# Second attention: where the projections of the next batch's first query and key stand among the heads

## The edit

For batches 1 to 3 the first query's projection moves from turn -4 (the scores of the thirteenth head of the batch before), place A, to turn -3 (the fourteenth head), place A. The first key's projection moves from turn -3, place A, to turn -3, place C. Nothing else is edited; the order of the jobs in the two PSUM banks, and the places where the other engines serve them, follow from the table.

```diff
-        QK = [((-4, "A"), (-3, "A")), ((0, "A"), (1, "C")), ((3, "A"), (3, "C")), ((8, "A"), (8, "C"))]
+        QK = [((-3, "A"), (-3, "C")), ((0, "A"), (1, "C")), ((3, "A"), (3, "C")), ((8, "A"), (8, "C"))]
         V = [(-2, "A"), (-1, "A"), (0, "C"), (1, "A")]
```

## The computation

```python
qkv = x @ w_qkv                                  # x: (4, 512, 512), w_qkv: (512, 1536)
qkv = qkv.reshape(b, s, 3, HEADS, HEAD_DIM)      # 16 heads of 32
q, k, v = (qkv[:, :, 0], qkv[:, :, 1], qkv[:, :, 2])
scores = jnp.einsum('bqhd,bkhd->bhqk', q / scale, k)
scores = jnp.where(causal_mask[None, None], scores, NEG)
attn = jax.nn.softmax(scores, axis=-1)
out = jnp.einsum('bhqk,bkhd->bqhd', attn, v).reshape(b, s, HIDDEN)
return out @ w_out
```

## Baseline

| | before |
|---|---|
| median of 3 runs | 1612.2 us (1611.37 to 1618.69) |
| the profiled execution | 1611.95 us, span 1609.9 us |
| TensorE matmul busy | 1468.3 us (91%) |
| VectorE busy | 981.4 us (61%) |
| ScalarE busy | 783.1 us (49%) |
| share of the chain of waits on TensorE | 68% |
| TensorE waiting for x2t_lo, from 1130 us on | 12.0 us in 3 waits, the longest 4.4 us |
| load of x2t_lo, issue to landing (min, median, max) | 8.9, 10.0, 10.0 us |
| store of k_moved, issue to landing (median) | 4.1 us |
| load of k_stack, issue to landing (median) | 4.6 us |

### Profiler output for the unedited kernel

One profiled execution on the slowest core, in us unless ns is written; L12 is line 12 of the kernel. 1 busy time (PEld: TensorE's weight loads), 2 busy tenths in 40 slices (PEclk: granted clock), 3 DMA queues, 4 the chain that ended last, 5 costly groups with the idle time before them and its releaser, 6 DMA issues.

```text
span 1609.9 us, 25434 instructions
## 1 busy us (share of the span) xinstructions
PE 1468.3 (91%) x9236; PEld 1277.4 (79%) x9236; DVE 981.4 (61%) x1427; ACT 783.1 (49%) x1380; POOL 318.5 (20%) x341
## 2 busy tenths in 40 slices
PE   4879989799999999999999969899798998998997
PEld 4767789689998999999999857677576887877875
DVE  6576546356667666656665446553276676675674
ACT  3366545234344444444344255445275666565563
POOL 7714212074444334000000042100000000000000
PEclk9979989899999999999999979999799999999998
DMA  6844378757665767665666263333345354453531
GB/s 216 232 108 150 119 252 270 260 200 245 226 226 197 235 233 227 203 230 187 223 220 213 74 222 138 129 151 118 119 117 166 97 148 140 125 148 106 140 99 39
DMA packets 169019, 279.67 MB, mean 174 GB/s; under 512 B 10737, under 2 KB 94193, under 8 KB 166898
## 3 DMA queue, kind: packets, MB, share of 16 engines
q1 hardware_dynamic: 153954, 235.19, 45.5%
q0 software_dynamic: 9552, 33.04, 6.0%
q10 hardware_dynamic: 5440, 10.49, 1.7%
HBM read 218.38 MB, written 60.29 MB: 173 GB/s over the span
## 4 chain that ended last, share of the span: by engine, by line
PE 68%; DVE 11%; DMA 10%; ACT 5%; issue 4%; SPq 1%; POOL 0%; ACTq 0%; DVEq 0%; POOLq 0%
PE up L1442 25%; PE y_ps L1459 12%; PE pj_l L2127 11%; PE o_ps_l L2160 3%; DMA x<-r_d 3%; PE t_ps_l L2151 3%; PE mlp_ps L1753 2%; DVE w_lo L1371 2%; DMA x2t_lo<-xt_lo 2%; PE s_ps_l L2141 2%; PE hid_ps L1737 2%; DMA w_raw<-in_L_ffn_w 2%; PE pj_l L989 2%; ACT w_hi L1315 1%; DMA k_moved<-k_hi_lo 1%
## 5 line engine op out<-in xcount | busy, mean ns | idle before, releaser
L1442 PE MATMUL up<-xs_hi,w_hi 128*128 128x256 f32 x1280 | 360.4, 282 | 12.3 <-DVE w_lo L1371 9.7
L1442 PE MATMUL up<-xs_lo,w_hi 128*128 128x256 f32 x1280 | 359.2, 281 | 0.0
L1442 PE MATMUL up<-xs_hi,w_lo 128*128 128x256 f32 x1280 | 358.9, 280 | 0.0
L1371 DVE TENSOR_TENSOR w_lo<-w_raw,w_hi 128x3072 fp32r<-128x3072 f32 x80 | 272.5, 3406 | 123.1 <-ACT w_hi L1315 122.3
L1442 PEld LDWEIGHTS up<-xs_hi,w_hi 128*128 128x128 f32 x1280 | 242.7, 190 | 19.8 <-DVE w_lo L1371 12.6
L1442 PEld LDWEIGHTS up<-xs_lo,w_hi 128*128 128x128 f32 x1280 | 242.5, 189 | 2.7
L1442 PEld LDWEIGHTS up<-xs_hi,w_lo 128*128 128x128 f32 x1280 | 242.6, 190 | 0.0
L1315 ACT CAST w_hi<-w_raw 128x3072 fp32r<-128x3072 f32 x80 | 221.5, 2769 | 31.4 <-DMA w_raw<-in_L_ffn_w 18.1
L1950 ACT ACTIVATE p_l<-s_ps_l,nmax_l 128x512 f32<-128x512 f32 (+3 forms) x256 | 133.5, 528 | 97.0 <-DVE nmax_l L2026 96.1
L2026 DVE TENSOR_REDUCE nmax_l<-s_ps_l 128x1 f32<-128x512 f32 (+3 forms) x256 | 113.4, 484 | 109.4 <-PE s_ps_l L2144 108.4
L1336 ACT ACTIVATE silu<-up 128x512 f32<-128x512 f32 x80 | 48.0, 600 | 220.5 <-PE up L1442 220.5
(11 more groups left out here) (302 smaller groups left out, 2969.7 us busy)
## 6 DMA issues: line engine op xcount, KB each, us to landing
w_raw<-in_L_ffn_w SPq DMA_DIRECT2D x240, 512.0 KB, 4.7
q_stack<-q_moved SPq DMA_DIRECT2D x60, 256.0 KB, 4.4
k_stack<-k_moved SPq DMA_DIRECT2D x60, 256.0 KB, 4.6
q_moved<-q_hi_lo SPq DMA_DIRECT2D x20, 512.0 KB, 2.6
k_moved<-k_hi_lo SPq DMA_DIRECT2D x20, 512.0 KB, 4.1
y_d<-y_rows ACTq DMA_DIRECT2D x20, 512.0 KB, 3.5
xin<-in_L_attn_x SPq DMA_DIRECT2D x4, 1024.0 KB, 6.6
xn_d<-xin SPq DMA_DIRECT2D x4, 1024.0 KB, 4.7
```

What stands on the lines that cost most here:

```text
L1371: eng.tensor_tensor(wlo[s][:], raw[:, r, :], whi[s][:].bitcast(F32), ALU.subtract).then_inc(wlo_done, 1)
L1442: last = eng.matmul(up_ps[q][n][:, j * SLOTS:(j + 1) * SLOTS], w[s][:, at], v[:, k, :], start=(step == 0), stop=(step == 3 * KC - 1))
```

## Timing with the edit

The kernel now needs 0.71% less time.

The changed kernel takes 1601.26 us (median of 11 runs, 1596.47 to 1608.65); beside it the kernel before took 1611.37 us (11 runs, 1606.93 to 1618.73). The two medians are 10.1 us apart. The ratio taken over all the runs is 0.9929, with a 95% interval of 0.9906 to 0.9951: 0.7% faster, which is about 11.4 us.

A forecast was written before the change was run, and what follows sets the result against it. TensorE was taken to bound the second attention, broken by the late input load. Three boundaries gain 15 to 18 us, less about 1 us and small new waits, giving 1597 us, 1592 to 1604 in 8 of 10 cases.

The forecast's parts named there:

- The cause: Three batch boundaries, first query's old place: some 4 us waiting for the input and 2 us behind it, 18 us in all.
- The share of the clock: Query's projection behind the input wait: matmul starts span 4.7 us against the key's 2.6, some 2 us lost per boundary.
- The thin turn: Thirteenth head's turn, left without a projection: ScalarE and VectorE set its pace, between about 4.3 and 5.3 us.
- the key's way back: New key's return as k_stack: 12.5 us needed, 13 us available; a miss costs a few tenths of a microsecond per boundary.
- The sum of 12.5 us: Key's return as k_stack: split 2.5 us, store 4.1, issues 1.3, load 4.6; just in time.
- The way to a slower kernel: Three boundaries: four thin turns lower TensorE's clock, 36 us less the 16 gained, near 1632 us; chance of slower 0.02.

## Review

### Why the prediction was mostly right

The kernel got faster because TensorE no longer stands still for the next batch's input. With the later input loads taken out altogether, the kernel before took 1592.75 instead of 1614.25 us, and its trace was 18.6 us shorter over the three batch boundaries; that is the price of the late load. The change recovers 11.9 us of it in its trace. The forecast was 1597 us, 15 us faster; 1601.26 us was measured, 10.1 us below the median of the kernel before and inside the range of 1592 to 1604. So the direction was right, and the gain was put too high, 15 us against 10 to 11. Point by point:

- **The cause was right.** The forecast laid the loss on the wait for the input and on the lower clock behind it. The first query of a batch waited 4.2, 3.4 and 4.4 us for the input, and its projection then ran at TensorE's lower clock (granted clock 0.50, which is 1.2 GHz, from 1228.1 to 1232.5, behind the 4.2 us of idling). In the changed kernel the profile shows no wait for the input, and the granted clock is 1.00 in all four turns around the boundary. The Trainium skill, in "TensorE: Matmul & The Clock Gate", section "HAM oscillation — how this bites in real kernels", tells the same: waits for DMA between groups of matmuls let the clock fall, and the next group starts slow. The trace agrees: behind the waits of 4.2 and 4.4 us the matmuls were slow from the first, behind the one of 3.4 us from the seventh. The forecast called the other two waits "a little shorter"; one was, and the other was the longest.
- **The share of the clock was a little too high.** Some 2 us were put at each boundary, 6 us in all. With the wait filled by matmuls of no use, but the load as late as before, the projection ran at full clock and the boundaries took 2.0, 0.7 and 2.5 us less, 5.3 us. The second was short because half of its projection had still run at the upper clock. The starts of the slow matmuls in the kernel before give the same: 2.1, 0.9 and 2.1 us over the 2.6 us of a projection at the upper clock.
- **The thin turn was on the edge of the forecast.** The thirteenth head's turn, without a projection, was put at 4.3 to 5.3 us, the upper end from a window cut at 5.3 us for the turn ahead of it; by the timeline that turn has 5.5 us (1217.62 to 1223.11). With the 8.8 us of the next it was 13.1 to 14.1 us. It took 5.2 and 8.8 to 9.1 us, 14.28, 14.00 and 13.77 us together. The 0.3 us more of the first are the end of the input's landing: the query was forecast to come up just after it, and came up with it. The same work with the old places and no load took 12.5 us. So moving the query out of the wait costs 4.5 us over the three boundaries: ScalarE and VectorE pace the thin turn (the waits in it are for the exponents, 0.5 to 0.8 us, and for VectorE's low parts, 0.2 us), and TensorE is busy for only 4.3 to 4.4 of its 5.0 to 5.2 us. Up to the fifteenth head's scores the change gains 4.8, 3.7 and 5.6 us, 14.1 in all, where 15 to 18 were forecast less about 1.
- **The step that was mis-sized is the key's way back.** "A few tenths of a microsecond" were allowed at each boundary; 1.4, 0.4 and 0.5 us were given back, 2.3 in all. The sum of 12.5 us had the store of the key at 4.1 us, a median over the whole stage. It took 5.9, 5.0 and 4.9 us. Two things stretched it. At all three boundaries the query's stacked loads were in flight beside it, issued from 2.15 us ahead of it. At the first boundary, besides, its last packets waited behind a fetch of the program's instructions on one DMA engine, some 0.9 us by comparison with the other two, for which the forecast had no term; so 0.9 of the 2.3 us are not the move's. The split (2.5 us) and the loads (6.0 us from their first issue to the scores) were as estimated. When the key alone was moved, so that the query's loads were over, the store took 2.7 us at two of the boundaries and the next batch's scores waited for nothing there; at the first it took 4.8 us, with such a fetch beside it. Over the seven traces of this case, leaving out the stores with a fetch in front of their last packets, the store took 5.4 to 5.9 us when issued 1.3 us behind the first of the query's three loads, 4.5 to 5.4 at 2.0 to 2.15 us behind, 4.0 to 4.7 at 2.7 us, 3.3 to 3.7 at 3.35 us, and 2.7 at 4.9 us or more. The Trainium skill, in "DMA: Bandwidth & Descriptors", section "Issuing engines are not separate DMA queues", says that transfers share the same 16 DMA engines and interleave; these lengths, from 2.7 us alone to 5.9 us beside the loads, fit that.
- **The key's move is not a gain by itself.** Moved alone it made the kernel 0.34% slower (1619.6 against 1614.78 us), since its old place then stands empty and TensorE waits 1.3 us for the exponents. It is part of the change because the query takes that slot; whether another place for it would do better was tried once: one place earlier, ahead of the fourteenth head's last scores, the kernel took 1613.35 us against 1614.25, and the gain was gone.
- **The way to a slower kernel did not come about.** Four thin turns in a row left the granted clock at 1.00 at all three boundaries; the longest wait within them is 0.95 us.

The numbers close: 18.6 us lost to the load before; 4.5 paid for the thin turn and 2.3 for the late key; 11.9 us left (18.57 less 4.46 less 2.26). From the first to the last head the profiled executions differ by 11.7 us, the medians by 10.1, and the ratio over all runs gives about 11.4.

### What to carry to other kernels

When a load comes too late, price the wait by a kernel without the load: it gives the ceiling (18.6 us here), and shows how much of it a reordering can get (11.9). Work moved out of a wait leaves a thinner stretch behind, which another engine may pace, so time both stretches, not the wait alone. Before a chain of transfers is moved closer to its reader, look which other transfers will fly beside it, and take its length from a place with the same neighbours instead of the median; and follow every engine's own order, since an earlier projection gave a later store here.

### What was not expected of the hardware

- A wait of 3.36 us left the clock up for six more matmuls, while waits of 2.3 to 2.9 us, in the kernel with the key one place earlier, were followed at once by matmuls at the lower clock (granted clock 0.51 for 3.5 us). In the kernel with the key alone moved, a wait of 1.31 us had the same end at one boundary (0.72 over 6.2 us) and not at the other two. The wait's length alone does not tell what the clock does.
- The same 512 KB store took 2.7 us by itself and 4.5 to 5.4 us when issued about 2 us behind the first of three loads of 256 KB.
- One fetch of 16 KB of the program's instructions beside that store went with 4.8 us instead of 2.7: the fetch took 1.6 us, and eight packets of 4 KB, one sixteenth of the store, came only behind it.
- Placing the key's projection 2.5 us earlier made its store leave 2.3 us later and cost the whole gain (1613.35 us).
